# The start of a transformer kernel: root, warming products and the first weight chunks

### Which function is being tuned?

```python
# layer 0 (self), 16 heads of 64
n = layer_norm(x, ln1_g, ln1_b)
q, k, v = n @ wq1.T, n @ wk1.T, n @ wv1.T
x = softmax(q k' / 8) v @ wo1.T + bo1 + x
# layer 1 (cross): the same with ln2 and keys, values from ctx; then a GEGLU block with ln3
# layer 2 (cross, 8 heads of 128) with a mask, a residual and a layer norm at the end
layer_norm(x, g, b) = (x - mean) * rsqrt(var + 1e-5) * g + b
```

### What does the change do?

Ten warming products become seven. The root of group 0 alone is taken by ScalarE (square root with the bias EPS) and VectorE (reciprocal); ScalarE calls its square root once on a constant ahead of that and its exponential once in step -1. The first two weight loads become four of half the size (256 columns), each rounded and subtracted by itself; for the second of them VectorE subtracts between its two operations on the transposed rows. TensorE waits for each of the first four parts alone.

```diff
-WARM_UP = 10
+WARM_UP = 7
-SELF_SPLITS, QK_SPLITS = 6, 4
+SELF_PARTS = ((0, 2), (2, 4), (4, 6), (6, 8), (8, 12), (12, 16), (16, 20), (20, 24))
+SELF_SPLITS, QK_SPLITS = len(SELF_PARTS), 6
+def low_parts(k):
+    return k + 1 if k < 4 else 4 + k // 2 - 1
...
 # SyncE
-                at = slice(COLS + 4 * n * P if n else 0, COLS + (4 * n + 4) * P)
+                at = slice(COLS + SELF_PARTS[n][0] * P if n else 0, COLS + SELF_PARTS[n][1] * P)
...
 # TensorE, queries
-                if v == SELF.first and k % 2 == 0:
-                    pe.wait_ge(self_low, k // 2 + 1)
+                if v == SELF.first:
+                    pe.wait_ge(self_low, low_parts(k))
...
 # TensorE, first_queries
-                pe.wait_ge(self_low, 1)
                 pe.wait_ge(ring_high, HIGHS[("head", v)] + 1)
                 for use in uses:
                     ring_empty(pe, use)
+                    pe.wait_ge(self_high, use[2] + 1)
                     for j in range(2):
-                        out, w_hi, w_lo = parts(use, j)
+                        out, w_hi, _ = parts(use, j)
                         pe.matmul(out, w_hi, x_hi, start=(j == 0), stop=False)
+                    pe.wait_ge(self_low, use[2] + 1)
+                    for j in range(2):
+                        out, _, w_lo = parts(use, j)
                         pe.matmul(out, w_lo, x_hi, start=False, stop=False)
...
 # ScalarE
+            act.wait_ge(const_ready, 2)
+            act.activation(primed[:, 0:1], eps[:, 0:1], ACT.Sqrt)
+
+            act.wait_ge(var_ready, 1)
+            act.activation(varp[:, 0, :], moments[:, 0, :, 1], ACT.Sqrt, bias=eps[:, 0:1]).then_inc(scaled_ready, 1)
             split_self(0)
-            act.wait_ge(const_ready, 2)
...
-                    if late(v) and s == 2 and f is not None:
+                    if (v, s) == (-1, 2) or late(v) and s == 2 and f is not None:
                         act.activation(primed[:, 0:1], eps[:, 0:1], ACT.Exp)
...
                     if (v, s) == (-2, 3):
-                        split_self(1)
-                        split_self(2)
-                        split_self(3)
+                        for n in range(1, QK_SPLITS):
+                            split_self(n)
...
 # VectorE, low
                 dve.tensor_scalar(ps, ps, scale, shift, ALU.mult, ALU.add).then_inc(scaled, 1)
+                if m == 0:
+                    split_self(1)
...
 # VectorE, norm_rows
+                if m == 0:
+                    dve.wait_ge(scaled_ready, 1)
+                    dve.reciprocal(rstd[:, 0, :], varp[:, 0, :]).then_inc(rstd_ready, 1)
...
                     if (v, s) == (-2, 3):
-                        split_self(1)
-                        split_self(2)
-                        split_self(3)
+                        for n in range(2, QK_SPLITS):
+                            split_self(n)
...
 # GpSimd
-                    if (v, s) in STATS_AT:
+                    if STATS_AT.get((v, s), 0) > 0:
                         root(STATS_AT[(v, s)])
```

More of the change, by code:

```diff
@@ L450, in self_split @@
         def self_split(n):
-            return (w[:, 4 * n:4 * n + 4, :] for w in (raw_self, *w_split["self"]))
+            return (w[:, slice(*SELF_PARTS[n]), :] for w in (raw_self, *w_split["self"]))
         def fold_parts(use):
@@ L1028, in _ @@
                     if (v, s) == (-2, 3):
-                        split_self(1)
-                        split_self(2)
-                        split_self(3)
+                        for n in range(1, QK_SPLITS):
+                            split_self(n)
                     if (v, s) == (-1, 3):
-                        split_self(4)
-                        split_self(5)
+                        for n in range(QK_SPLITS, SELF_SPLITS):
+                            split_self(n)
                     if s % 2:
```

### Where does the old version spend its time?

How to read it: one execution, slowest core, us unless ns; L and a number is a source line. 1 busy time by engine, 2 the same in 40 slices (tenths; PEclk the granted TensorE clock), 3 DMA queues, 4 the chain that set the end, 5 groups by cost and what they waited for, 6 DMA issues and landing times.

```text
span 226.2 us, 8763 instructions; the slowest of 8 cores (225.5 to 226.3 us)
## 1 busy us (share of the span) xinstructions
PE 219.0 (97%) x3804; PEld 202.2 (89%) x3804; DVE 171.7 (76%) x358; ACT 163.5 (72%) x292; POOL 87.0 (38%) x94
## 2 busy tenths in 40 slices
PE   7999999999999999999999999999999999999990
PEld 7888999999998999999899899899999989888780
DVE  2768798789969768947976983889688377858885
ACT  3547988688779677687857886599759919839581
POOL 2027458456545440924333240416046033013352
PEclk9999999999999999999999999999999999999999
DMA  5760740233310320000000000000000000000001
GB/s 148 176 199 5 176 130 6 47 130 109 98 46 4 109 82 0 3 3 4 4 3 3 0 3 3 3 3 0 3 3 4 0 3 1 3 0 3 26 26 46
DMA packets 5767, 9.15 MB, mean 40 GB/s; under 512 B 1473, under 2 KB 3521, under 8 KB 5730
## 3 DMA queue, kind: packets, MB, share of 16 engines
q1 hardware_dynamic: 5730, 8.60, 13.7%
HBM read 8.07 MB, written 0.52 MB: 38 GB/s over the span
## 4 chain that ended last, share of the span: by engine, by line
PE 93%; DVE 3%; ACT 1%; issue 1%; POOLq 0%; POOL 0%; DVEq 0%; ACTq 0%
PE ps_ring L273 13%; PE ps_ring L274 12%; PE ps_ring L275 12%; PE ps_o L738 8%; PE ps_ring L707 8%; PE ps_s L681 7%; PE ps_ring L777 7%; PE ps_ring L597 4%; PE ps_ring L780 3%; PE ps_s L696 3%; PE ps_o L758 3%; PE ps_ring L634 3%; PE ps_o L538 2%; PE ps_ring L572 2%; PE ps_ring L553 2%; PE ps_ring L560 2%
## 5 line engine op out<-in xcount | busy, mean ns | idle before, releaser
L1335 POOL TENSOR_TENSOR prob<-prob,ssum 128x1024 f32<-128x1024 f32 (+1 forms) x24 | 38.8, 1618 | 84.7 <-DVE ssum L1220 84.7
L904 ACT ACTIVATE qk<-ps_ring 128x512 f32<-128x512 f32 (+1 forms) x78 | 46.1, 596 | 17.6 <-PE ps_ring L275 13.0
L904 ACT ACTIVATE vt<-ps_ring 128x512 f32<-128x512 f32 x48 | 28.7, 601 | 16.1 <-PE ps_ring L275 14.2
L1218 DVE TENSOR_REDUCE ssum<-prob 128x16 f32<-128x1024 f32 (+1 forms) x24 | 24.8, 1035 | 5.1 <-ACT prob L935 4.9
L935 ACT ACTIVATE prob<-prob 128x1024 f32<-128x1024 f32 (+1 forms) x24 | 22.0, 916 | 9.2 <-DVE prob L1213 9.2
L1213 DVE TENSOR_TENSOR prob<-ps_s,smax 128x1024 f32<-128x1024 f32 (+1 forms) x24 | 25.1, 1045 | 0.7
L1206 DVE TENSOR_REDUCE smax<-ps_s 128x16 f32<-128x1024 f32 (+1 forms) x24 | 24.8, 1033 | 1.1 <-PE ps_s L681 0.4
L707 PE MATMUL ps_ring<-ident,prob 128*128 128x128 f32 x160 | 21.4, 273 | 0.0
L1110 DVE TENSOR_TENSOR ot_lo<-ps_o,ot_hi 128x512 fp32r<-128x512 f32 x32 | 20.4, 679 | 1.4 <-ACT ot_hi L904 1.3
L904 ACT ACTIVATE ot_hi<-ps_o 128x512 fp32r<-128x512 f32 x32 | 17.4, 599 | 3.9 <-PE ps_o L738 3.7
L738 PEld LDWEIGHTS ps_o<-pt,vt 64*64 64x64 f32 x1024 | 16.4, 134 | 3.7 <-issue 2.7
(11 more groups left out here) (162 smaller groups left out, 598.6 us busy)
## 6 DMA issues: line engine op xcount, KB each, us to landing
wo_raw<-in_wo SPq DMA_DIRECT2D x2, 512.0 KB, 6.0
raw_a<-in_wqk SPq DMA_DIRECT2D x3, 256.0 KB, 5.2
raw_a<-in_wv SPq DMA_DIRECT2D x1, 512.0 KB, 5.5
raw_b<-in_wq SPq DMA_DIRECT2D x1, 512.0 KB, 6.9
raw_a<-in_wq SPq DMA_DIRECT2D x1, 512.0 KB, 3.4
raw_b<-in_w_geglu SPq DMA_DIRECT2D x1, 512.0 KB, 4.4
raw_b<-in_wo SPq DMA_DIRECT2D x1, 512.0 KB, 5.5
kt<-in_ctx SPq DMA_DIRECT2D x1, 384.0 KB, 3.5
```

The lines of the kernel that those rows point to most:

```text
L904: return act.activation(dst, src, ACT.Copy)
L1218: dve.tensor_reduce(total, p, AX_X, ALU.add).then_inc(sum_done, 1)
L1335: pool.tensor_tensor(p, p, ssum[:, u % 2, 0:a.heads].unsqueeze(2).to_broadcast([P, a.heads, SEQ]), ALU.mult).then_inc(prob_ready, 1)
```

### How fast was the old version?

| | before |
|---|---|
| time, median of 3 (lowest, highest) | 228.25 us (228.23, 228.72) |
| profiled execution: time / span of its slowest core | 228.3 / 226.3 us |
| TensorE busy over the span | 97% |
| granted TensorE clock, mean of core 0 | 0.999 |
| chain of work that ended last, share by engine | TensorE 93%, VectorE 3%, ScalarE 1%, issue 1% |
| first query product (use 0) on cores 0, 1, 3, 5, 7 | 7.71, 7.44, 7.60, 7.00, 7.64 us |
| first product of query 2, query 4, query 6 on core 0 | 9.53, 11.34, 13.15 us |
| transposes of group 1, first scores, on core 0 | 14.65, 14.96 us |
| issue of group 1's rows (waits for the third weight load), of wv1 (waits for the fourth), on core 0 | 7.71, 8.34 us |
| ScalarE from the end of the query 4 copy to the start of the query 6 copy, on core 0 | 12.92 to 14.13 us |
| one identity product of 128 columns: records of the first ten, of the last ones of the four | 421 ns, 275 ns |

### What did the forecast say?

The prediction took the ten warming products to bound the start of real work on TensorE, busy 97% of the time behind it. Starting 0.9 us earlier gave 228.25 - 0.9 = 227.35; forecast 227.4 us, 226.7 to 228.4 with 8 chances in 10.

### Faster or slower?

The edit hardly moved the run time (+0.31%).

The kernel became slower: 228.99 us (228.0 to 230.6) against 228.32 us (228.1 to 228.7), ratio 1.0031, 95% interval 1.0018 to 1.0043. One execution of each kernel (252.9 and 256.2 us) fell in a slower state of the chip, and it is left out of the ratio and the ranges. The executions of the kernel before lie within 0.6 us of each other, those of the changed one within 2.6 us. The forecast was 0.9 us faster.

A forecast was written before the change was run, and what follows sets the result against it.

The forecast's parts named there:

- the sum: Whole kernel: an earlier start of real products on TensorE saves 0.9 us, 228.25 - 0.9 = 227.35 us.
- The ten products bind the start, 0.46 us each: TensorE's start: warming products run from 1.52 to 6.15 us; seven, at 0.46 us each, end at about 4.76.
- The root in 0.6 us instead of 1.11, rows ready near 5.0 us: Normalised rows ahead of the transposes: two short operations take about 0.6 us instead of 1.11; rows ready near 5.0.
- A half load lands 1 us earlier and the rows' high part ends by 6.4: First weights, core 7: half-size load lands perhaps 1 us before 6.24, rounds faster; high part ends by about 6.4, not 7.45.
- The first query product starts near 6.8 us: TensorE behind the transposes and four products: first query product starts near 6.8 us instead of 7.4 to 7.7.
- TensorE has work to cover VectorE's extra subtraction: Low part of the rows: VectorE's extra subtraction delays it by some 0.4 us, which TensorE has work to cover.
- The fourth old load does not bind: Weight loads: the fourth old load still lands at 8.2 us, but query 4 starts only near 10.3.
- The second table load fits between two copies: ScalarE: the second table load, 1.28 us, fits between its copies of query 4 and query 6.
- 0.9 us earlier, kept to the end: From the first query products to the kernel's end: the 0.9 us gained early is kept, giving 227.35 us.
- The clock may rise later: TensorE's early query products at half speed for 2 to 3 us, plus more waits: 228.9 us; slower had chance 0.10.

### Why was the prediction wrong?

The main cause: with three warming products taken away TensorE stood idle for up to 0.62 us ahead of the transposes of the first rows. On the core where x landed last its clock then stayed at 1.2 GHz until about 10.4 us, while another core had 2.4 GHz from about 7.3 us on. That core's first scores started at 16.05 us against 13.80 to 14.36 on the other seven, its span was 227.3 us against 225.7 at most, and the slowest core sets the time. With two products put back and all else kept, so that no gap is left, the kernel took 227.93 us instead of 228.99; with three put back 228.23; and the kernel before with three products taken out and nothing else took 230.62 us against 228.33.

In the profiles of the changed kernel and of the kernel before with seven products, the five cores that came to the transposes with a low clock behind a gap of 0.62 to 1.03 us all kept it until 9.5 to 10.5 us, and the five with a low clock and a gap of 0.04 to 0.27 us did not. That a late clock is also behind the long spans of the other executions, which have no trace, is inferred from their number: 26 of 168 core spans were over 226.6 us in the changed kernel, 1 of 80 in it with nine products and 1 of 80 with ten, and none of 192 in the kernel before. Whether the idle time as such delays the clock, or the time at which TensorE resumes, stays open.

The step that failed is the sum, 0.9 us earlier and kept to the end. It put the idle time ahead of the transposes at nothing, although its own terms (products end at 4.76 us, rows ready near 5.0) leave about 0.24 us of it, and it counted the transposes and the four products behind them at 0.43 and 1.37 us, as if TensorE's clock rose as before. On the core with the longest gap the first scores came 1.7 to 2.2 us later than on the other seven. The sum was also too high for the other cores: the median core span fell from 226.0 to 225.6 us, by 0.4.

Point by point:

- *The ten products bind the start, 0.46 us each.* Right for the slowest cores. With ten of them and everything else changed the time did not move (228.23 against 228.33), and with nine it fell by another 0.3. On two cores of the kernel before the clock rose early, the ten ended at 5.4 us, and the rows bound the start.
- *The root in 0.6 us instead of 1.11, rows ready near 5.0 us.* Right: 0.60, and 5.05 on core 0. But it was read as a single number. On the core where the load of x ended 0.38 us later they were ready at 5.44, and seven products end at 4.88, not at 4.76.
- *A half load lands 1 us earlier and the rows' high part ends by 6.4.* Right in effect: the rounding began 1.6 us earlier on core 7, the high part ended at 6.36.
- *The first query product starts near 6.8 us.* On seven cores it started at 6.17 to 7.12, on core 2 at 7.54.
- *TensorE has work to cover VectorE's extra subtraction.* Not on every core. On the two that started earliest, cores 0 and 4, TensorE waited about 0.2 us for that subtraction's result.
- *The fourth old load does not bind.* Right: query 4 started at 10.22 us on core 0, 1.12 earlier than before.
- *The second table load fits between two copies.* Right: 11.82 to 13.10 us on core 0, the next copy at 13.22, and its first scores still 1.1 us earlier.
- *0.9 us earlier, kept to the end.* What was gained by the first scores was kept: 211.2 to 211.4 us from there to the end on every core. But it was less than 0.9. The slowest of the seven ordinary cores had 225.7 us against 226.3 before. On one of them, core 7, the transposes began 0.87 us earlier, but the four unread products behind them took 1.73 us instead of 1.27, as more of them ran at 1.2 GHz, and the first scores came 0.70 us earlier.
- *The clock may rise later.* The prediction named this as its strongest way to the other side, with half speed for 2 to 3 us and 228.9 us, and so had the mechanism and nearly the time; the waits of VectorE and of the smaller loads that it added to it cost nothing measurable where ten products stood ahead (228.23 us against 228.33). To any slower outcome it gave one chance in ten. That was the misjudgement: not a typical core had to be struck, only one of eight. 26 of 168 core spans were over 226.6 us, 15%; if cores fell independently, an execution would escape with a chance of 0.85 to the eighth power, 0.27, and 4 of 21 escaped. The terms of the sum were read on cores 0 and 7, and the time is that of the worst of eight.

The Trainium skill, "TensorE: Matmul & The Clock Gate", section "What's actually happening", says that the lower clock is the default, that activity releases it, and that the point where it changes does not follow the kernel's start. The traces agree, here from core to core of one execution: in the kernel before, with the same products from 1.52 us on, cores 4 and 5 finished the ten in 3.9 us and had full speed at the transposes, while cores 0 and 6 took 4.63 us and reached it only in the last of the four products behind them.

### What carries over to other kernels?

Filler that keeps TensorE busy until the first real operand is there should be sized by the latest arrival over all cores and executions, not by the one in one trace; here two more products than seven, 0.46 us each on paper, brought the long spans from 26 of 168 to 1 of 80. Where the metric is the slowest of eight cores, weigh a rare loss by the chance that at least one of the eight has it, and look at the spans of all cores before the sum of one. When a clock's rise is at stake, read it from the spacing of equal products.

### What did the runs show of the hardware?

- A gap of 0.62 us ahead of the clock's rise went with a clock that was low for some 3 us longer than on the other cores. With the clock still low, gaps of 0.04 to 0.27 us (five cores of the changed kernel) and of 0.15 and 0.17 us (two cores with eight products) went with no such delay, and gaps of 0.74 to 1.03 us (four cores of the kernel before with seven products) all went with one.
- Gaps of 0.80 to 1.05 us did no harm on the four cores whose clock had risen by the gap's end: transposes in 0.44 us and query products 0.12 us apart behind them.
- The granted clock of the profile read 1.00 while query products ran 0.21 us apart, half their later speed.
- An unexplained wait of 1.54 us stood inside a block of score products on one core of the kernel before with seven products; the profile names no releaser. It was not reproduced or isolated.
